# Bilinear field interactions on TensorE: 64-dimension pair products against 32-dimension half products joined by accumulating DMAs

**Profiler page.** One profiled execution on the slowest core, in us unless ns is written; L12 is line 12 of the kernel. 1 busy time (PEld: TensorE's weight loads), 2 busy tenths in 40 slices (PEclk: granted clock), 3 DMA queues, 4 the chain that ended last, 5 costly groups with the idle time before them and its releaser, 6 DMA issues.

```text
span 697.3 us, 8716 instructions
## 1 busy us (share of the span) xinstructions
PE 642.2 (92%) x3472; PEld 226.3 (32%) x3472; DVE 452.5 (65%) x390; ACT 64.5 (9%) x109; POOL 303.1 (43%) x324
## 2 busy tenths in 40 slices
PE   0157999999999999999999999999999999999997
PEld 0022333333333333333333333333333333334342
DVE  0033678787888788878678788788888888860000
ACT  0111101110000010000310100100000001001111
POOL 6777777777777761430677777700000000000000
PEclk9998999999999999999999999999999999999999
DMA  7112222222222231212122232211111111000000
GB/s 248 26 28 62 64 67 65 77 71 64 82 67 83 65 82 46 72 50 61 44 70 75 65 83 65 67 57 39 57 38 58 39 58 39 20 1 0 0 1 0
DMA packets 23466, 39.33 MB, mean 56 GB/s; under 512 B 7905, under 2 KB 8033, under 8 KB 23298
## 3 DMA queue, kind: packets, MB, share of 16 engines
q1 hardware_dynamic: 13186, 28.26, 12.9%
q0 software_dynamic: 10240, 10.51, 6.9%
HBM read 38.73 MB, written 0.00 MB: 56 GB/s over the span
## 4 chain that ended last, share of the span: by engine, by line
PE 86%; POOL 9%; issue 3%; ACT 1%; DMA 1%; DVE 0%
PE prod L201 48%; PE zsum L225 25%; PE prod L255 10%; POOL raw L169 9%; PE turned L184 3%; PE prod L208 1%; ACT h L309 0%; DMA idx<-ids 0%; DMA raw<-tbl,idx 0%; DVE y L331 0%; ACT emb L283 0%; ACT diag L281 0%; ACT y L313 0%
## 5 line engine op out<-in xcount | busy, mean ns | idle before, releaser
L331 DVE TENSOR_TENSOR y<-prod,emb 128x1024 f32<-128x1024 f32 x380 | 441.4, 1218 | 163.2 <-PE prod L201 161.9
L169 POOL DMA_INDIRECT raw<-tbl,idx x320 | 302.9, 946 | 150.0 <-issue 95.5
L201 PE MATMUL prod<-emb,kw 64*128 64x512 f32 x1520 | 364.4, 612 | 0.0
L201 PEld LDWEIGHTS prod<-emb,kw 64*128 64x128 f32 x1520 | 137.0, 187 | 208.4 <-issue 115.4
L225 PE MATMUL zsum<-y,cst 128*32 128x512 f32 x1560 | 190.6, 604 | 1.4 <-DVE y L331 1.4
L225 PEld LDWEIGHTS zsum<-y,cst 128*32 128x32 f32 x1560 | 41.8, 110 | 131.7 <-issue 83.9
L184 PE MATMUL turned<-cst,raw 128*128 128x128 f32 x160 | 28.0, 301 | 48.3 <-DMA raw<-tbl,idx 46.6
L281 ACT COPY diag<-turned 64x512 f32<-64x512 f32 x40 | 23.2, 580 | 429.8 <-PE turned L184 429.8
L255 PE MATMUL prod<-z,w_sb 128*128 128x512 f32 x112 | 48.6, 594 | 0.0
L184 PEld LDWEIGHTS turned<-cst,raw 128*128 128x128 f32 x160 | 17.9, 148 | 77.7 <-issue 42.2
L255 PEld LDWEIGHTS prod<-z,w_sb 128*128 128x128 f32 x112 | 21.1, 190 | 27.5 <-issue 27.5
(11 more groups left out here) (3 smaller groups left out, 0.3 us busy)
## 6 DMA issues: line engine op xcount, KB each, us to landing
kw<-kstream SPq DMA_DIRECT2D x78, 320.0 KB
raw<-tbl,idx POOLq DMA_INDIRECT x320
w_sb<-w SPq DMA_DIRECT2D x1, 1792.0 KB
w_sb<-w SPq DMA_DIRECT2D x1, 512.0 KB
idx<-ids SPq DMA_DIRECT2D x1, 160.0 KB, 2.6
cst<-consts SPq DMA_DIRECT2D x1, 95.0 KB, 2.9
z<-dense_t SPq DMA_DIRECT2D x1, 64.0 KB
w_sb<-w SPq DMA_DIRECT2D x1, 1.0 KB
```

Source lines behind the costliest of these rows:

```text
L169: pool.indirect_dma_start(raw[:, slot, t, EMBED * f:EMBED * (f + 1)], None, tables[field], bass.IndirectOffsetOnAxis(ap=idx[:, TPH * h + t ...
L201: last = pe.matmul(acc[:, f, :], w[rows, :], emb[rows, h, n, :], start=True, stop=True, tile_position=(EMBED * f, 0))
L331: dve.tensor_tensor(y[:, S % Y_RING, :, :], prod[S % PRODS][:, :, :], e, ALU.mult).then_inc(y_ready, 1)
```

**Old kernel.**

| what | value |
|---|---|
| time, median of 3 runs | 700.35 us (699.03 to 700.5) |
| the profiled execution's own time | 699.07 us |
| its span | 697.3 us |
| TensorE matmul (PE) busy | 642.2 us, 92% |
| TensorE weight load (PEld) busy | 226.3 us, 32% |
| VectorE (DVE) busy | 452.5 us, 65% |
| ScalarE (ACT) busy | 64.5 us, 9% |
| GpSimd (POOL) busy | 303.1 us, 43% |
| DMA moved | 39.33 MB, mean 56 GB/s |

**Computes.**

```python
e = jnp.stack([tbl_f[ids[:, f]] for f in range(40)], axis=1)      # (1024, 40, 64)
p, q = e[:, _ROW], e[:, _COL]                                     # the 780 pairs i < j
z = jnp.einsum('bpk,epk,bpe->bp', p, kernel, q)                   # kernel (64, 780, 64)
h = jnp.concatenate([z, dense_ctx], axis=1)                       # (1024, 796)
h = jnp.maximum(h @ W_top1 + b_top1, 0.0)                         # 512
h = jnp.maximum(h @ W_top2 + b_top2, 0.0)                         # 256
y = h @ W_top3                                                    # (1024, 1)
```

**Modification.** The steps of blocks n and m become mostly "quads": two fields of block n against four other fields (two blocks), of which each step computes only 32 of the 64 dimensions. A quad takes two steps, one for each half of the dimensions; VectorE writes the first half's products to a buffer of the ring `low`, the second's to the ring `high`. For every two quads one DMA, issued by GpSimd between the gathers, adds 128x2048 of `high` onto `low`, and TensorE's sums read only `low`: one pair of sum matmuls for two steps. What does not fill a quad stays as before, in the ring `plain`. ScalarE writes four more copies of a block, 32 partitions each, for most blocks. Space in SBUF comes from rings in place of whole tensors (`emb`, with 6 blocks, `quad`), and the weights of the first two dense layers are loaded late, over buffers that are free by then. The host packs the matrices and the rows of `w1` in the new order. The buffers for gathered rows are 7 in place of 8.

```diff
@@ -12,20 +12,23 @@
...
 DENSE_ROW = P - DENSE
-SEL = 30
+SEL = 60
 TABLE_ROWS = [1250, 1250, 1250, 1000, 125000, 125000, 1250, 125000, 1250, 12500, 12500, 1250, 12500, 1000,
...
-LAG = 3
+K_RING, RAW_RING, EMB_RING, QUAD_RING, DIAG_RING, PRODS = 4, 7, 6, 11, 2, 3
+LOW_RING, HIGH_RING, PLAIN_RING = 12, 6, 4
+UNITS_A_BATCH = 4
 LEAD = 2
+QUADS = BLOCKS // 2 - 1
+SLOT_ROWS = 4
+ROUNDS_A_GROUP = 32 // SLOT_ROWS
+GATHER_AHEAD = 3
+SUM_LAG = 10
...
 def plan():
-    steps, tiles = [], []
+    steps, units = [], []
     for n in range(BLOCKS):
-        for m in range(n):
-            steps.append(("full", n, m))
-            for f in range(2):
-                tiles.append([(2 * m, 2 * n + f), (2 * m + 1, 2 * n + f)])
+        for m in range(n // 2):
+            units.append(("quad", n, m, len(steps) + 1))
+            steps += [("quad", n, m, half, len(units) - 1) for half in range(2)]
+        if n % 2:
+            units.append(("pairs", n, n - 1, len(steps)))
+            steps.append(("pairs", n, n - 1, 0, len(units) - 1))
         if n % 4 == 3:
-            steps.append(("diag", n, n))
-            tiles.append([(2 * b + 1, 2 * b) for b in (n - 3, n - 2)])
-            tiles.append([(2 * b, 2 * b + 1) for b in (n - 1, n)])
-    return steps, tiles
-STEPS, TILES = plan()
-NSTEPS, NTILES = len(STEPS), len(TILES)
...
+def pairs_of(u):
+    kind, n, m, _ = UNITS[u]
+    if kind == "quad":
+        return [[(4 * m + g, 2 * n + f) for g in range(4)] for f in range(2)]
+    if kind == "pairs":
+        return [[(2 * m, 2 * n + f), (2 * m + 1, 2 * n + f)] for f in range(2)]
+    return [[(2 * b + 1, 2 * b) for b in (n - 3, n - 2)], [(2 * b, 2 * b + 1) for b in (n - 1, n)]]
+def z_place(u, f):
+    turn = u // 2
+    return turn // ROUNDS_A_GROUP, 32 * (2 * (u % 2) + f), SLOT_ROWS * (turn % ROUNDS_A_GROUP)
...
-    return min(GROUP // 2 * (g + 1), NSTEPS) // BATCHED - (0 if min(GROUP // 2 * (g + 1), NSTEPS) % BATCHED else 1)
+    return (min(2 * ROUNDS_A_GROUP * (g + 1), NUNITS) - 1) // UNITS_A_BATCH
+def pair_ends(p):
+    h, i = divmod(2 * p + 1, NQUADS)
+    return h * NSTEPS + UNITS[QUAD_UNIT[i]][3]
+def batch_due(B):
+    h, j = divmod(B, NBATCH)
+    return h * NSTEPS + max(UNITS[u][3] + (SUM_LAG if UNITS[u][0] == "quad" else 3) for u in BATCHES[j])
+def batch_of(h, u):
+    return h * NBATCH + u // UNITS_A_BATCH
...
         ident = cst[:, 0:P]
-        sel = cst[:, P:P + SEL + 32]
+        sel4 = cst[:, P:P + SEL]
...
         raw = sb("raw", [P, RAW_RING, TPH, P])
-        emb = sb("emb", [P, HALVES, BLOCKS, HALF])
+        emb = sb("emb", [P, EMB_RING, HALF])
+        quad = sb("quad", [P, QUAD_RING, 2, HALF])
         diag = sb("diag", [P, DIAG_RING, 2, HALF])
         kw = sb("kw", [P, K_RING, CHUNK, P])
-        y = sb("y", [P, Y_RING, 2, HALF])
+        low = sb("low", [P, LOW_RING, 2 * HALF])
+        high = sb("high", [P, HIGH_RING, 2 * HALF])
+        plain = sb("plain", [P, PLAIN_RING, 2 * HALF])
         z = sb("z", [P, HALVES, GROUPS, HALF])
-        w1_sb = sb("w1_sb", [P, GROUPS, HID1])
-        w2_sb = sb("w2_sb", [P, HID1 // P, HID2])
         w3_sb = sb("w3_sb", [P, HID2 // P])
         b1_sb = sb("b1_sb", [P, HID1 // P])
         b2_sb = sb("b2_sb", [P, HID2 // P])
-        h1 = sb("h1", [P, HID1 // P, HALF])
-        h2 = sb("h2", [P, HID2 // P, HALF])
-        out_sb = y[0:1, 0, :, :].rearrange("p f c -> p (f c)")
+        w1_sb = raw[:, :, :, :].rearrange("p r t c -> p (r t c)")[:, 0:GROUPS * HID1].rearrange(
+            "p (g n) -> p g n", g=GROUPS)
+        w2_sb = diag[:, 0, :, :].rearrange("p f c -> p (f c)").rearrange("p (k n) -> p k n", n=HID2)
+        h1 = high[:, 0:2, :].rearrange("p s (m c) -> p (s m) c", c=HALF)
...
-            return h * NSTEPS + [s for s, x in enumerate(STEPS) if x[0] == "diag"][k]
...
+        def wait_added(eng, p):
+            eng.wait_ge(added[p % (LOW_RING // 2)], 16 * (p // (LOW_RING // 2) + 1))
         @block.sync
         def _(sp):
...
         def _(pool):
+            def gather(b, t, f):
+                h, n = divmod(b, BLOCKS)
+                slot, field = b % RAW_RING, 2 * n + f
+                if (t, f) == (0, 0) and b >= RAW_RING:
+                    pool.wait_ge(block_turned, b - RAW_RING + 1)
+                pool.indirect_dma_start(
+                    raw[:, slot, t, EMBED * f:EMBED * (f + 1)], None, tables[field],
+                    bass.IndirectOffsetOnAxis(ap=idx[:, TPH * h + t, field:field + 1], axis=0),
+                ).then_inc(gathered[slot], 16)
+            def add(p):
+                pool.wait_ge(y_ready, pair_ends(p) + 1)
+                i, k = 2 * p % LOW_RING, 2 * p % HIGH_RING
+                pool.dma_start(low[:, i:i + 2, :].rearrange("p s c -> p (s c)"),
+                               high[:, k:k + 2, :].rearrange("p s c -> p (s c)"),
+                               accum_op=ALU.add).then_inc(added[p % (LOW_RING // 2)], 16)
             pool.wait_ge(idx_in, 16)
+            adds = 0
             for b in range(HALVES * BLOCKS):
-                h, n = divmod(b, BLOCKS)
-                slot = b % RAW_RING
-                if b >= RAW_RING:
-                    pool.wait_ge(block_turned, b - RAW_RING + 1)
-                for t in range(TPH):
-                    for f in range(2):
-                        field = 2 * n + f
-                        pool.indirect_dma_start(
-                            raw[:, slot, t, EMBED * f:EMBED * (f + 1)], None, tables[field],
-                            bass.IndirectOffsetOnAxis(ap=idx[:, TPH * h + t, field:field + 1], axis=0),
-                        ).then_inc(gathered[slot], 16)
+                due = 0
+                if b >= GATHER_AHEAD:
+                    h, n = divmod(b - GATHER_AHEAD, BLOCKS)
+                    while adds + due < PAIRS and pair_ends(adds + due) <= h * NSTEPS + LAST[n]:
+                        due += 1
+                for i in range(2 * TPH):
+                    gather(b, i // 2, i % 2)
+                    for k in range(due * i // (2 * TPH), due * (i + 1) // (2 * TPH)):
+                        add(adds + k)
+                adds += due
+            for p in range(adds, PAIRS):
+                add(p)
...
-                    pe.wait_ge(emb_ready, b)
+                    pe.wait_ge(turned_free, b)
...
             def sum_batch(B):
                 h, j = divmod(B, NBATCH)
-                steps = BATCHES[j]
-                first = 2 * steps[0]
-                g = first // GROUP
-                if first % GROUP == 0 and h * GROUPS + g:
+                units = BATCHES[j]
+                g = units[0] // 2 // ROUNDS_A_GROUP
+                if units[0] // 2 % ROUNDS_A_GROUP == 0 and h * GROUPS + g:
                     pe.wait_ge(z_saved, h * GROUPS + g)
-                pe.wait_ge(y_ready, h * NSTEPS + steps[-1] + 1)
-                for s in steps:
-                    S = h * NSTEPS + s
+                for u in units:
+                    if UNITS[u][0] == "quad":
+                        wait_added(pe, (h * NQUADS + NUMBER[u]) // 2)
+                    else:
+                        pe.wait_ge(y_ready, h * NSTEPS + UNITS[u][3] + 1)
+                for u in units:
                     for f in range(2):
-                        q = 2 * s + f
-                        c, slot = 32 * (q % 4), (q % GROUP) // 4
-                        last = pe.matmul(zsum[c:c + 32, :], sel[:, SEL - 2 * slot:SEL - 2 * slot + 32],
-                                         y[:, S % Y_RING, f, :], start=(slot == 0),
-                                         stop=(q + 4 >= min(NTILES, GROUP * (g + 1))), tile_position=(0, c))
+                        _, c, row = z_place(u, f)
+                        if UNITS[u][0] == "quad":
+                            ys = low[:, (h * NQUADS + NUMBER[u]) % LOW_RING, HALF * f:HALF * (f + 1)]
+                            ones = sel4
+                        else:
+                            ys = plain[:, (h * len(PLAIN_UNIT) + NUMBER[u]) % PLAIN_RING, HALF * f:HALF * (f + 1)]
+                            ones = sel2
+                        end = u + 2 >= min(NUNITS, 2 * ROUNDS_A_GROUP * (g + 1))
+                        last = pe.matmul(zsum[c:c + 32, :], ones[:, SEL - 32 - row:SEL - row], ys,
+                                         start=(row == 0), stop=end, tile_position=(0, c))
                 last.then_inc(batch_summed, 1)
             turns, sums = 0, 0
             for S in range(HALVES * NSTEPS):
...
                     turn(turns)
                     turns += 1
-                while sums < HALVES * NBATCH and (
-                        sums // NBATCH * NSTEPS + BATCHES[sums % NBATCH][-1] + LAG <= S):
+                while sums < HALVES * NBATCH and batch_due(sums) <= S:
                     sum_batch(sums)
                     sums += 1
...
             def save_block(b):
                 h, n = divmod(b, BLOCKS)
                 act.wait_ge(block_turned, b + 1)
-                d, q = b // 4, n % 4
```

(190 more changed lines are left out.)

7 lines of the change are left out of this document (2 added, 5 removed).

**Outcome.** New time over old: 1.1727, so slower.

| | before | after |
|---|---|---|
| time, median | 699.69 us (4 runs, 699.01 to 700.5) | 820.31 us (4 runs, 817.47 to 824.22) |
| span of the profiled execution | 697.3 us | 822.4 us |
| TensorE busy | 642.2 us, 92% | 629.2 us, 77% |
| VectorE busy | 452.5 us, 65% | 447.6 us, 54% |
| GpSimd busy | 303.1 us, 43% | 400.3 us, 49% |

The changed kernel takes 1.1727 times as long (95% interval 1.1676 to 1.1779). TensorE and VectorE do no more work than before and idle more. The page of the changed kernel shows what is full: the slices of the span (in tenths), then the DMA queues (packets, MB, share of 16 engines), then the chain by line and three groups.

A forecast was written before the change was run, and what follows sets the result against it. TensorE was taken to bound the kernel between opening gathers and dense layers: 700 - 88 = 612 us, plus stalls of 12, 4 and 8 us makes 636, plus 20 us of VectorE waiting makes 656 us, range 622 to 790.

The forecast's parts named there:

- TensorE bounds the kernel before, and fewer sum matmuls would show: Between opening gathers and dense layers, TensorE is the limit; sum matmuls fall from 780 to 420, saving 88 us.
- the forecast step: In the product steps, one step falls from 1.46 to 1.24 us, still just above VectorE's 1.16 us.
- Small stalls of 16 us beside the adds: Gathers on GpSimd queue behind adds waiting for products: 12 us at the second half's start, 4 us at the opening.
- The price of an add: On the DMA engines, 90 adds of 1.05 MB each at the weight queue's 314 GB/s need 300 us.
- The rival with the doubled price: On the DMA queues, two operands double the adds to 600 us, queues need 740 us, time near 840 us; chance 0.2.
- Whether the adds fit beside the steps: Adds' 300 us plus the two present queues' 138 us fit into some 500 us, though not smoothly.
- 20 us of VectorE waiting: During the steps, VectorE waits for the adds, adding 20 us and taking 636 to 656 us.
- 8 us for the last adds: A stall of 8 us for the last adds, an estimate.

**Why the prediction was wrong.**

The forecast was 656 us with a range of 622 to 790 us; the change took the kernel from 699.69 to 820.31 us. The main cause: 90 accumulating DMAs of 128x2048 float32 cost 5.33 us each of all 16 DMA engines, 480 us in all, and so all but fill the engines during the steps, while TensorE waits in its own order for each to land. With a plain copy of the same data in place of each add, at 2.79 us each, the kernel took 698.02 us; with no transfer it took 658.52 us (both leave out part of the sums).

- **TensorE bounds the kernel before, and fewer sum matmuls would show: right, but 68 us in place of 88, and the forecast step came out by luck.** With the adds left out and all else of the change in place, a step took 150/121 = 1.24 us between 150 and 300 us, exactly the forecast step. But two errors cancel in that. The forecast started from 1.46 us, taken from a longer stretch with the change of half in it, where the kernel before needs 150/106 = 1.42 us between 150 and 300 us. And the sums on TensorE's chain did fall by 0.215 us a step, near the forecast 0.225, but the products, which it had left as they were, rose there from 0.92 to 0.96 us. So 0.175 us a step was gained, 68 us over 390 steps. A likely part of the rise is that the faster step stands close to VectorE's 1.13 us: TensorE's weight loads for the products waited longer for VectorE, 130 us in the kernel without adds against 91 us.
- **Small stalls of 16 us beside the adds (4 at the opening, 12 at the start of the second half): right in kind, too small.** Without adds, the stretch from 300 to 350 us held only 22 steps, where 40 is the steady count: 22 us for the start of the second half, of which the kernel before had some 3 us itself. GpSimd's waits for products, thought to matter there, cost 6 us: without them that kernel took 652.35 us. TensorE also waited 10.1 us for ScalarE's copies of a block between 300 and 360 us, which the change makes more numerous and the forecast had not counted. With the smaller gain, this makes 658.5 us without adds, where the forecast's terms give 700 - 88 = 612, and 628 with these 16.
- **The price of an add: the step that failed.** The forecast priced each add at the weight queue's rate for one pass over its bytes, 300 us for all. Measured, the adds took 480 us of the engines and the copies 251 us: one pass was even a little cheaper than assumed, and an add costs 1.91 times a copy of the same size, which is the factor that was missing. It is a price of the transfer and not of crowding: a packet of an add took 629 ns in the median at a DMA share of 0.93 and at 1.03, and a packet of a copy 327 ns. The Trainium skill, "Collectives: The Full Stack", section "The bandwidth ceiling: the fold count and why AG ≠ RS ≠ AR", puts the slowness of an inline add in a collective ring on its two source reads, with a measured ratio of 1.93 between AllGather, which copies, and ReduceScatter, which adds. This case's 1.91, within one core, is close to it. An add of half the bytes, which would read as many bytes as the copy and write half, took 340 ns a packet, which fits that too; but that it is the second read, and not another property of an accumulating write, no run here separates.
- **The rival with the doubled price, 600 us for the adds and a time near 840 us, had a chance of 0.2.** It had the right kind of price but too high a one, 6.67 us an add, and came near 820 in part by luck: the queue of the adds and gathers and the weight queue took 602 us of the engines and not 740, and the rest of the time is stretches in which the engines were not full, of which the rival had counted only 105 us, for the opening and the dense layers.
- **Whether the adds fit beside the steps: they do not.** The forecast let them fit. But an add comes every 390/90 = 4.3 steps, 5.4 us at 1.24 us each, and in that time the DMA engines owe 5.33 us for it and some 1.0 to 1.4 us for weights and gathers. With the adds given more room (8 buffers for the second halves and sums up to 15 steps behind in place of 10) the DMA share was 1.03, a step took 1.40 us and the kernel 782.22 us. This is about the limit by engine time, still 83 us above the kernel before.
- **Who waits for an add: the forecast had 20 us of VectorE waiting and 8 us for the last adds.** VectorE was not seen to wait for one in the changed kernel; TensorE waited 120.7 us in 40 waits. An add landed 9.4 us after its issue, and the next batch of sums, 10 steps behind its quads, often had to wait for it with all later products behind it, so that the DMA engines were busy for 0.93 of the time and not all of it. More room gave back 38 us in all for the whole kernel (820.31 to 782.22 us); the deeper ring alone, 818.71 us, gave back next to nothing, so it is the later sums, alone or with the ring, that did it. Even at the copy's price these waits are larger than forecast: the copies cost 40 us against the kernel without transfers.
- **The granted clock** averaged 0.911 in the changed kernel, below the 0.995 of before, so that it stood for part of the time at 1.2 GHz in place of 2.4. It is not the DMA load by itself that lowers it: with the engines at a share of 0.97 it read 1.00 from 600 to 650 us of the changed kernel. With the adds gone, and with them TensorE's long waits, it read 1.00 from 150 to 300 us, where the changed kernel had 0.92; so the waits are its likely cause. It lengthened the loop as well: a batch of sums on the chain took 3.50 and 3.64 us between 560 and 600 us, and 1.92 us between 600 and 680 us, where the loop was bound by the adds all the same. What it cost in all was not separated.

So from 658.5 us upwards: transfers at a copy's price cost 40 us (698.0), for the most part at the opening and the start of the second half, where a transfer is issued behind gathers and TensorE waits for it in its order; adding rather than copying costs the other 122 us, of which 38 us could be had back by later sums. At the copy's price the time would have lain inside the range, so the price put it outside. How much of the 40 us a better order of gathers and transfers would save was not tried.

**What to carry to other kernels.**

Price an accumulating DMA in engine time before moving work onto it: count its bytes for each operand, put it beside all other transfers of the same stretch, and compare the sum with the time of the steps it must hide behind. Taking 0.175 us a step from TensorE was worth 41 us, but it was paid for with 5.33 us of DMA every 4.3 steps, 5.4 us, on engines that had been busy for 0.25 of the time before. When transfers take near the whole budget, their latency rises too (an add landed after 9.4 us at a share of 0.93 and after 14.2 us at 1.03), and an engine that waits for them in its own program order loses on top.

**What was unexpected of the hardware.**

- Into SBUF from SBUF, 1.05 MB in 2.79 us of 16 engines is 376 GB/s for copies; the accumulating form wrote 197 GB/s. An add of half the bytes cost 0.54 of the price.
- GpSimd's time to issue rose with the form, not the size: 567 ns for a copy of 128x2048, 965 ns for an add of it, 967 ns for an add of 128x1024.
- Other queues paid: a 320 KB weight load landed 6.8 us after issue beside the adds, 4.0 us beside the copies and 2.9 us without either. TensorE was not seen to wait for the weights.
